# Query softmax sums taken from the attention product in a fused vision block

### Which function is being tuned?

```python
# tokenizer: depthwise 3x3 conv, projection 64 -> 256, gelu, rms norm  -> h
q = softmax(heads(x @ Wq + bq), axis=-1)      # 16 heads of 16, x = layernorm(h)
k = softmax(heads(x @ Wk + bk), axis=-1)
v = heads(x @ Wv + bv)
k_sum = k.sum(axis=-2, keepdims=True)
d_inv = 1.0 / (q * k_sum).sum(axis=-1, keepdims=True)
context = einsum('bhnd,bhne->bhde', k, v)
y = einsum('bhnd,bhde->bhne', q, context) * d_inv + q
h = h + (y @ Wo + bo)
# feed-forward: layernorm, ternary w1 (256 -> 1024), gelu, layernorm, ternary w2 (1024 -> 256), residual
h = h + ffn(layernorm(h))
```

### What was edited?

The matrix `kv` that the queries are multiplied by gets eight more columns for each half, with a one where the row belongs to the head (`head_columns`). The product then gives the softmax sum of each head beside its denominator, for queries that are not yet scaled. The numerator and the denominator both carry the unscaled query, so their ratio is what it was; one reciprocal of twice the width inverts both, and GpSimd scales the queries with the second half (`normalise_q`) after the product and before it adds them. `head_sums` and `invert_sums` are called for the 8 key groups alone. The output bias is loaded as two single rows (partitions 0 and 32), ahead of the last piece of the input; the large weights wait for that piece. The lists of calls of all engines are reordered throughout; of that, only a sample is shown.

```diff
-    CC = P + HH
+    CC = P + 2 * HH
-        rden = sb("rden", [P, T, KH, HH])
+        rden = sb("rden", [P, T, 2, KH, HH])
...
                 load_x(3)
+                for part in (0, 32):
+                    sp.dma_start(bo_rows[part:part + 1, :], bc_in[:, D:2 * D]).then_inc(S["bo_in"], 16)
                 load_x(4)
-                load_rows(1, 3, "bc_in")
+                load_row(b2_bc, 2, "bc_in")
+                sp.wait_ge(S["x_in4"], 16)
                 sp.dma_start(w1n, w1_in.rearrange("p h n -> p (h n)")).then_inc(S["w12_in"], 16)
...
                 def transpose_q(m, h):
                     if h == 0:
-                        pe.wait_ge(S["q_done"], 2 * m + 2)
+                        pe.wait_ge(S["exp_done"], GA + m + 1)
...
+                def normalise_q(m, j):
+                    pool.wait_ge(S["rden_done"], T * m + 2 * j + 2)
+                    e = q_all[:, T * m + 2 * j:T * m + 2 * j + 2, :].rearrange("p t (n d) -> p t n d", d=HD)
+                    r = rden[:, 2 * j:2 * j + 2, 1, :, :].rearrange("p t h n -> p t (h n)").unsqueeze(3).to_broadcast([P, 2, NH, HD])
+                    tt(e, e, r, ALU.mult).then_inc(S["q_done"], 1)
...
                 def add_q(m, j):
                     pool.wait_ge(S["num_done"], T * m + 2 * j + 2)
+                    pool.wait_ge(S["q_done"], 2 * m + j + 1)
...
+                def head_columns():
+                    dve.wait_ge(S["consts"], 1)
+                    for h in range(KH):
+                        ins = copy(kv[:, h, P + HH:CC], mask[:].rearrange("p (n d) -> p n d", d=HD)[:, :, 0])
+                    ins.then_inc(S["head_columns_ready"], 1)
...
                 def invert_den(m, t):
-                    ps = psK[t % 2][:, 0:KH * CC].rearrange("p (h c) -> p h c", h=KH)
                     dve.wait_ge(S["qc_done"], T * m + t + 1)
-                    nc.vector.reciprocal(rden[:, t, :, :], ps[:, :, P:CC]).then_inc(S["rden_done"], 1)
+                    if m > 0:
+                        dve.wait_ge(S["q_done"], 2 * (m - 1) + t // 2 + 1)
+                    nc.vector.reciprocal(rden[:, t, :, :, :].rearrange("p k h n -> p h k n"),
+                                         psK[t % 2][:, 0:KH * CC].rearrange("p (h c) -> p h c", h=KH)[:, :, P:CC].rearrange("p h (k n) -> p h k n", k=2)).then_inc(S["rden_done"], 1)
...
                 def split_out_bias():
                     dve.wait_ge(S["consts"], 1)
-                    dve.wait_ge(S["bc_in"], 16)
-                    ts(out_bias[0:1, :], bo_bc[0:1, :], BROW, None, ALU.mult)
+                    dve.wait_ge(S["bo_in"], 32)
+                    ts(out_bias[0:1, :], bo_rows[0:1, :], BROW, None, ALU.mult)
...
# VectorE's list, start of stage A
                 split_proj_bias()
-                norm_columns()
+                head_columns()
+                split_out_bias()
                 stats_z(0, 0)
                 stats_z(0, 1)
+                epsilons(0)
                 gather_z(0)
-                split_out_bias()
-                epsilons(0)
                 variance_z(0)
...
# GpSimd's list, start of stage B
-                normalise(8, 0)
-                normalise(8, 1)
+                normalise_q(0, 0)
                 add_q(0, 0)
+                normalise_q(0, 1)
                 add_q(0, 1)
```

More of the change, by code:

```diff
@@ L243, in load_x, with load_row @@
                     sp.dma_start(xpad[:, first:XCH[i], :], x[:, first:XCH[i], :]).then_inc(S[f"x_in{i}"], 16)
-                def load_rows(first, last, name):
-                    rows = bc_in[:, first * D:last * D].to_broadcast([P, (last - first) * D])
-                    sp.dma_start(bc[:, first:last, :], rows.rearrange("p (k d) -> p k d", d=D)).then_inc(S[name], 16)
+                def load_row(dst, i, name):
+                    sp.dma_start(dst, bc_in[:, i * D:(i + 1) * D].to_broadcast([P, D])).then_inc(S[name], 16)
                 load_x(0)
@@ L876, in _ @@
                 diagonal(7)
+                gelu_y(0, 0)
+                gelu_y(0, 1)
                 diagonal(8)
@@ L909, in _ @@
                 norm_z(2, 3)
+                take_xT(1, 0)
+                take_xT(1, 1)
                 gelu_y(4, 0)
@@ L959, in _ @@
                 norm_z(7, 2)
+                exps(5)
                 norm_z(7, 3)
@@ L989, in _ @@
                 gelu_g(0, 1)
+                gelu_g(0, 2)
                 square_g(0, 1)
-                gelu_g(0, 2)
                 high_g(0, 1)
                 gelu_g(0, 3)
+                gelu_g(0, 4)
                 take_yT(1, 0)
+                high_g(0, 2)
                 take_yT(1, 1)
-                high_g(0, 2)
-                gelu_g(0, 4)
+                square_g(0, 2)
+                square_g(0, 3)
                 high_g(0, 3)
-                square_g(0, 2)
+                gelu_g(0, 5)
                 high_g(0, 4)
-                square_g(0, 3)
                 square_g(0, 4)
-                gelu_g(0, 5)
+                square_g(0, 5)
                 gelu_g(0, 6)
-                square_g(0, 5)
+                take_qT(2, 0)
+                gelu_g(0, 7)
+                take_qT(2, 1)
                 square_g(0, 6)
-                take_qT(2, 0)
-                take_qT(2, 1)
-                gelu_g(0, 7)
                 exps(11)
@@ L1016, in _ @@
                 high_g(0, 5)
+                high_g(0, 6)
                 high_x2(1, 0)
                 high_x2(1, 1)
-                high_g(0, 6)
                 high_g(0, 7)
                 gelu_g(1, 0)
+                high_g(1, 0)
+                square_g(1, 0)
                 gelu_g(1, 1)
-                high_g(1, 0)
+                square_g(1, 1)
+                high_g(1, 1)
                 gelu_g(1, 2)
+                take_yT(2, 0)
+                take_yT(2, 1)
+                high_g(1, 2)
                 gelu_g(1, 3)
-                high_g(1, 1)
-                square_g(1, 0)
-                high_g(1, 2)
-                take_yT(2, 0)
-                square_g(1, 1)
-                take_yT(2, 1)
+                gelu_g(1, 4)
+                high_g(1, 3)
+                square_g(1, 2)
+                square_g(1, 3)
                 take_qT(3, 0)
-                high_g(1, 3)
+                square_g(1, 4)
+                gelu_g(1, 5)
                 take_qT(3, 1)
-                square_g(1, 2)
-                gelu_g(1, 4)
-                gelu_g(1, 5)
-                square_g(1, 3)
-                square_g(1, 4)
                 gelu_g(1, 6)
@@ L1323, in _ @@
                 add_square(1, 7)
+                normalise_q(3, 0)
+                add_q(3, 0)
                 residual(2)
-                add_q(3, 0)
+                normalise_q(3, 1)
                 add_q(3, 1)
+                add_square(2, 1)
                 power_g(1)
-                add_square(2, 1)
                 add_square(2, 2)
@@ L1436, in invert_sums @@
                     dve.wait_ge(S["hsum_done"], i + 1)
-                    if i >= 2:
-                        dve.wait_ge(S["k_done"] if i - 2 < GA else S["q_done"], 2 * (i - 2 if i - 2 < GA else i - 2 - GA) + 2)
+                    need(dve, S["k_done"], 2 * (i - 2) + 2)
                     nc.vector.reciprocal(rs[:, i % 2, :], sm[:, i % 2, :]).then_inc(S["rs_done"], 1)
@@ L1671, in _ @@
                 low_xT(0, 0)
[L1672 removed]
                 low_xT(0, 1)
                 stats_z(2, 0)
+                split_weights()
+                variance_z(1)
+                convolve(3, 3)
                 stats_z(2, 1)
                 epsilons(2)
+                convolve(3, 4)
                 gather_z(2)
[L1678 to L1680 removed]
+                convolve(3, 5)
                 variance_z(2)
[L1682 removed]
+                top(0, 0)
                 convolve(4, 0)
[L1684 removed]
+                convolve(4, 1)
+                top(0, 1)
                 shift(0, 0)
[L1686 removed]
                 stats_z(3, 0)
+                shift(0, 1)
+                stats_z(3, 1)
                 low_xT(1, 0)
[L1689 to L1690 removed]
+                gather_z(3)
+                low_xT(1, 1)
                 epsilons(3)
[L1692 to L1693 removed]
                 convolve(4, 2)
[L1695 removed]
                 variance_z(3)
+                convolve(4, 3)
                 head_sums(0)
[L1698 to L1699 removed]
                 top(1, 0)
@@ L1702, in _ @@
                 shift(1, 0)
+                low_xT(2, 0)
                 top(1, 1)
+                shift(1, 1)
                 stats_z(4, 0)
-                shift(1, 1)
+                low_xT(2, 1)
+                convolve(4, 4)
+                stats_z(4, 1)
+                convolve(4, 5)
+                gather_z(4)
                 epsilons(4)
-                stats_z(4, 1)
-                convolve(4, 3)
-                gather_z(4)
-                convolve(4, 4)
                 low_xT(3, 0)
-                convolve(4, 5)
                 variance_z(4)
+                top(2, 0)
                 head_sums(1)
```

(70 more changed lines are left out.)

376 lines of the change are left out of this document (173 added, 203 removed).

### What did one profiled run look like?

One profiled execution on the slowest core, in us unless ns is written; L12 is line 12 of the kernel. 1 busy time (PEld: TensorE's weight loads), 2 busy tenths in 40 slices (PEclk: granted clock), 3 DMA queues, 4 the chain that ended last, 5 costly groups with the idle time before them and its releaser, 6 DMA issues.

```text
span 245.6 us, 4117 instructions; the slowest of 8 cores (239.0 to 245.6 us)
## 1 busy us (share of the span) xinstructions
PE 211.8 (86%) x1362; PEld 159.0 (65%) x1362; DVE 210.3 (86%) x455; ACT 161.3 (66%) x301; POOL 150.3 (61%) x147
## 2 busy tenths in 40 slices
PE   0895986749999999998898999999988999797990
PEld 0472544637888888887777666865867467653870
DVE  2833999779989989995779799999998799999975
ACT  2560867698799878115334899998867496769600
POOL 5071674263785894753506998979659958366640
PEclk9999795897999999999999999999999799999977
DMA  7899500000000000000000000000110001100013
GB/s 104 135 186 243 207 4 0 0 1 3 0 0 4 1 0 3 0 0 0 3 0 4 0 0 0 3 0 0 47 43 4 0 0 43 43 3 3 3 47 125
DMA packets 4394, 7.73 MB, mean 31 GB/s; under 512 B 530, under 2 KB 2964, under 8 KB 4116
## 3 DMA queue, kind: packets, MB, share of 16 engines
q1 hardware_dynamic: 4224, 7.44, 12.4%
q10 hardware_dynamic: 148, 0.02, 0.1%
HBM read 5.36 MB, written 2.10 MB: 30 GB/s over the span
## 4 chain that ended last, share of the span: by engine, by line
PE 40%; DVE 32%; issue 9%; DMA 5%; ACT 5%; SPq 3%; POOL 3%; DVEq 0%; POOLq 0%; ACTq 0%
PE psM L357 11%; PE psK L348 11%; DVE late L1583 7%; DVE e_keys L1573 6%; DMA bc<-in_bc 5%; PE psX L326 3%; PE psP L486 3%; SPq L243 2%; PE psM L496 2%; POOL late L1186 2%; PE psM L348 2%; DVE y L1612 2%; DVE conv L1380 2%; DVE stB L1535 2%; DVE conv L1605 2%
## 5 line engine op out<-in xcount | busy, mean ns | idle before, releaser
L1186 POOL TENSOR_TENSOR late<-late,e_keys 128x512 f32<-128x512 f32 x23 | 33.4, 1452 | 11.5 <-ACT e_keys L854 9.0
L496 PE MATMUL psM<-w2T,xn 128*128 128x256 f16 x128 | 30.6, 282 | 2.9 <-DVE e_keys L1573 1.6
L841 ACT ACTIVATE late<-psP,b1c,gelu_scale 128x512 f32<-128x512 f32 x32 | 24.4, 775 | 12.3 <-PE psP L486 9.4
L1573 DVE SCALAR_TENSOR_TENSOR e_keys<-late,g2c,xn 128x512 f16<-128x512 f32 x32 | 30.8, 976 | 1.5 <-ACT xn L848 1.5
L496 PE MATMUL psM<-w2T,e_keys 128*128 128x256 f16 x128 | 30.6, 282 | 0.0
L357 PE MATMUL psM<-xn,e_keys 128*128 128x256 f32 x128 | 29.0, 379 | 0.0
L348 PE MATMUL psK<-wqk_hi,xT_hi 128*128 128x256 f16 x80 | 23.4, 292 | 2.7 <-DVE wqk_lo L1634 2.7
L357 PEld LDWEIGHTS psM<-xn,e_keys 128*128 128x128 f32 x128 | 23.7, 190 | 3.0
L348 PE MATMUL psK<-wqk_lo,xT_hi 128*128 128x256 f16 x80 | 23.3, 292 | 0.0
L348 PE MATMUL psK<-wqk_hi,xT_lo 128*128 128x256 f16 x80 | 23.3, 291 | 0.0
L1147 POOL TENSOR_TENSOR e_keys<-e_keys,rs 128x512 f32<-128x512 f32 x16 | 17.7, 1123 | 8.8 <-DVE rs L1439 8.8
(11 more groups left out here) (184 smaller groups left out, 569.7 us busy)
## 6 DMA issues: line engine op xcount, KB each, us to landing
late<-in_w SPq DMA_DIRECT2D x2, 1024.0 KB, 16.5
out<-y SPq DMA_DIRECT2D x6, 256.0 KB, 2.2
xpad<-in_x SPq DMA_DIRECT2D x3, 264.0 KB, 13.0
late<-in_wqk SPq DMA_DIRECT2D x1, 512.0 KB, 11.5
out<-y SPq DMA_DIRECT2D x4, 128.0 KB, 1.8
late<-in_last SPq DMA_DIRECT2D x1, 384.0 KB, 12.8
proj<-in_proj SPq DMA_DIRECT2D x1, 256.0 KB, 4.0
bc<-in_bc SPq DMA_DIRECT2D x1, 256.0 KB, 13.3
```

The lines of the kernel that those rows point to most:

```text
L496: ins = mm(psM[t // 2][:, (t % 2) * D:(t % 2 + 1) * D], ga[:, c % HB, t * P:(t + 1) * P], w2T[:, c, :], start=(c == 0 and t % 2 == 0 and g ...
L841: fn(g[:, c % GB, :], psP[c % 2][:], ACT.Gelu, scale=gelu_scale[:], bias=b1c[:, c:c + 1]).then_inc(S["g_done"], 1)
L1186: tt(s12[:, 1, :], s12[:, 1, :], sq[:, c % SB, :], ALU.add).then_inc(S["sum_done"], 1)
L1573: stt(g_lo[:, c % HB, :], g[:, c % GB, :], g2c[:, c:c + 1], g_hi[:, c % HB, :], ALU.mult, ALU.subtract).then_inc(S["glo_done"], 1)
```

### How long did it take before?

| | before |
|---|---|
| median of 3 runs | 244.95 us |
| the profiled execution, its own time | 247.35 us |
| span of its slowest core | 245.6 us |
| spans of the 8 cores | 239.0 to 245.6 us |
| TensorE matmul busy | 211.8 us (86%) |
| VectorE busy | 210.3 us (86%) |
| ScalarE busy | 161.3 us (66%) |
| GpSimd busy | 150.3 us (61%) |
| chain that ended last | TensorE 40%, VectorE 32%, issue 9%, DMA 5%, ScalarE 5%, GpSimd 3% |

### Faster or slower?

Slower: a run takes 1.6% more time than it did.

The changed kernel is slower: 249.64 us (median of 4 runs, 248.61 to 252.87) against 244.69 us for the kernel before in the same comparison (243.78 to 245.28). The ratio is 1.0162, with a 95% interval of 1.0127 to 1.0197. The ratios with intervals leave out executions in which one die ran longer at a lower clock than the other, the profiled one among them, so they are not the quotients of the medians (here 1.020). On a second chip both were slower and nearer to each other: 253.39 against 251.81 us, ratio 1.0067 (1.0001 to 1.0132).

The account below looks back on a forecast made before the run. The prediction took VectorE and TensorE to bound the kernel together where the change acts. Its terms, 2.5 + 2.5 - 0.5 = 4.5 us, took 244.95 to about 240.5 us, with a range of 236.5 to 244.3 us.

Parts of the forecast that it names:

- one sentence on the other side: Every round's path to the feed-forward: scaling behind the product adds four times 2.25 us, giving about 249 us; chance of slower 0.10.
- The 6 us taken from VectorE are worth 2.5 us in the second stage: Second stage: most of the VectorE work removed lies there; 2.5 us won, close to TensorE's idle time there.
- the 1 us that was allowed for all additions: VectorE: wider denominator reciprocals and two small copies add an estimated 1 us against the 6.95 us removed.
- TensorE's idle time of 3.07 us: Between 140 and 200 us: work taken from VectorE comes back only until TensorE binds, which has 3.07 us idle.
- In the first round the shorter path and the later scaling nearly cancel; 0.5 us lost: First round: earlier transposes of the queries nearly cancel GpSimd's scaling before adding, 2.25 us in a round; 0.5 us lost.
- The spread bias load costs 5.8 us, of which 2.5 come back: Start: VectorE's 5.8 us bias wait should go, but the convolution's inputs and the projection then bind; 2.5 us won.

### Why was the prediction wrong?

The prediction was 240.5 us, 4.5 us faster; the kernel became slower, with a ratio of 1.0162 (medians 249.64 against 244.69 us). Its one sentence on the other side, 249 us because the scaling lengthens every round and TensorE cannot take up what VectorE lost, came out near the measured time. The direction of its argument held, but the closeness of the number is in part luck: it had four equal losses of 2.25 us, and measured were 2.2 and 1.3 us lost in the first two stretches, 2.9 won in the third and 2.8 lost in each of the next two.

**The main cause.** The second stage, from the first transposed queries to the last output tile, takes 132.6 us instead of 126.3 on core 0, and 132.0 instead of 126.3 over the medians of the cores. On core 0 TensorE is idle in it for 15.6 instead of 11.6 us, and its busy work takes 117.0 instead of 114.7 us at a mean granted clock of 0.95 instead of 0.97. Moving the softmax sums into the attention product is what costs it: it puts GpSimd's scaling between the product and the addition that TensorE waits for. With that move alone, old loads and old order kept, the stage took 134.7 us and the kernel 3.6% more than before (interval 2.85 to 4.34%). A kernel on the same chip that kept the sums on VectorE in the old order had a stage of 129.2 us (median of the cores), with no more idle TensorE than before and a second round of 23.8 us instead of 28.1. The new loads and the new order win part back: on that chip the changed kernel with only its tail in the old order stands at 1.74% (1.18 to 2.30%).

**The 6 us taken from VectorE are worth 2.5 us in the second stage.** This is the step that failed: that stage, for which the sum had 2.5 us won and 0.5 lost, lost 5.7 us. VectorE hardly gained there: it is busy for 115.5 us after and 116.3 before (medians of the cores), and for 117.7 on core 0. Of the 6.95 us of sums and reciprocals only three quarters, 5.2 us, lay in that stage. The denominators' reciprocals grew from 242 to 347 ns, 1.7 us for the 16 and not within the 1 us that was allowed for all additions, and the 32 instructions that split the gelu's output into a low half grew from 977 to between 1018 and 1045 ns, 1.3 to 2.2 us. And TensorE's idle time of 3.07 us was no stock to draw on: it came of single waits for other engines, and TensorE has 3.5 us more of it in the whole stage now.

**In the first round the shorter path and the later scaling nearly cancel; 0.5 us lost.** This term saw the right path and sized it too small, and the sum had nothing for the same path in the later rounds. The stretch from the first transposed queries to the first residual addition grew from 12.1 us to 13.7 at the full clock, and to 14.3 on core 0, where the clock was low for part of it. GpSimd's four operations in series take 4.9 us there; before, both halves of the queries were scaled while GpSimd had nothing else to do. Through the second addition 3.5 us are lost (3.0 where the clock stayed up), and a kernel with the scaling left out loses only 1.0 us there, so 2.0 to 2.5 are the scaling's. In the old order the same stretch takes 40.6 us with the scaling ahead of the addition, 37.4 with it behind (on a second chip) and 35.9 in the kernel before (36.0 on that second chip), at the full clock and with equal work on GpSimd: there 3.2 of the 4.7 us lost are the cost of the place, not of the work, and the second round loses more than the first (2.9 against 1.8 us).

**The spread bias load costs 5.8 us, of which 2.5 come back.** On core 0 the bias was ready 6.7 us earlier but VectorE's next convolution started only 0.8 us earlier (21.11 instead of 21.94 us). GpSimd's new list begins with centring the query and key weights and waits 10.3 us for their load, and VectorE's statistics wait for GpSimd in turn; on core 6 VectorE even waits 5.4 us for the single rows. By the end of the first stage the lead is 1.5 us (median of the cores, 107.5 instead of 109.0), 0.7 on a second chip. That term was right in sign and about 1 us too large.

**What the sum left out: the clock.** TensorE's granted clock is at the lower of its two levels (1.2 instead of 2.4 GHz) for 14 us of the second stage on core 0, before for 8. With the sums moved in the old order, TensorE stands 2.12 us for GpSimd in the second round. On six cores the clock falls after it, the matmuls right behind take 0.42 instead of 0.27 us, and the round takes 28.0 to 28.4 us; on the two where it stays at 1.00 the round takes 26.7. So a stop cost up to 1.7 us on top of its length, but not every time. The section TensorE: Matmul & The Clock Gate, "What's actually happening", of the Trainium skill states that the low clock is the array's default and that activity releases it; the falls behind these stops agree. Of the 6.3 us of core 0, 2.3 are longer busy time, of which 0.55 is work moved into the stage; how the rest divides between the clock and the wider products was not measured.

**What stays open.** The scaling is not all of it. Leaving it out of the changed kernel brought the second addition 2.5 us forward, yet the stage ended no earlier, but took 134.9 us: in the last round of core 0 TensorE waits 1.9, 1.3 and 1.2 us for VectorE with or without it, and the clock was lower (0.92). Putting it behind the addition in the new order made the kernel 4% slower than before, although the first stretch shrank to 13.0 us. Giving the tail its old order moved the loss into the window ahead (31.7 instead of 28.8 us) and left the ratio at 1.0174. No kernel had the whole new order with the sums left on VectorE, so what that order costs or wins by itself in the changed kernel is not shown. Whether some order can turn the freed VectorE time into time for the kernel was not settled, nor where the 4.5 us come from that the old order still loses with the addition first (130.8 against 126.3 us).

### What carries over to other kernels?

Work that is taken from a busy engine is a gain only if the dependency it leaves behind is no longer than before: here a scaling that ran ahead of its use on a half-idle engine became two steps between a product and its transposes. Price the path first and the load second, and in every round: here the second round lost more than the first in the old order. When a stop of TensorE is added, allow for the slower matmuls that can follow it (up to 1.7 us behind a stop of 2.12 us here). Count freed time only in the stage where it lies, and look at several cores before calling a busy time changed. And when one wait is removed at the start, look for what the next engine in line waits for before counting it.

### What did the runs show of the hardware that was not expected?

An instruction of VectorE that reads two tensors from the on-chip memory stretches beside GpSimd. On core 0 of the changed kernel the same instruction takes 0.74 us with GpSimd idle and 1.76 us when GpSimd starts one just ahead of it:

```profile
143.58 0.74 DVE L1588 SCALAR_TENSOR_TENSOR e_keys<-late,g2c,xn 128x512 f16<-128x512 f32 x1
...
144.74 1.31 POOL L1193 TENSOR_TENSOR late<-late,e_keys 128x512 f32<-128x512 f32 x1 [1.63 <-ACT e_keys L858]
144.85 1.76 DVE L1588 SCALAR_TENSOR_TENSOR e_keys<-late,g2c,xn 128x512 f16<-128x512 f32 x1
```

SBUF — State Buffer, "SBUF: two separate sides", of the Trainium skill calls the port pair that VectorE and GpSimd share an exclusive lock, held for a whole instruction. Waiting out the rest of GpSimd's 1.31 us and then taking 0.74 would make 1.94 us, against the 1.76 measured, so the rows agree roughly. The mean of the 32 such instructions follows where GpSimd's work is put: 977 ns before, 962 with the scaling of the queries left out (cores 0 to 3), 1018 to 1045 in the changed kernel, and 1128 to 1163 with the same scaling put behind the additions. So moving work on GpSimd is not free for VectorE.

The three other chips granted less than the full clock for parts of the dense first stage, on one of them on cores 4 to 7 alone. In the kernel before on the second chip, core 4 had 0.81 from 101 to 116 us with TensorE busy for 13.6 of the 15 us, though it had 1.00 from 90 to 100 us with TensorE busy throughout. The first chip showed 1.00 from 60 to 110 us, with TensorE busy for 49.2 of the 50 us on core 0. TensorE: Matmul & The Clock Gate, "Seeing it yourself", of the Trainium skill states a current limit of 13/16 of the clock once three cores of a die run dense matmuls, held while the load lasts. The level of 0.81 agrees with it; that it came in stretches, and on the first chip not at all, does not. The kernel before took 251 to 255 us on those chips instead of 245, so each ratio is taken within one chip.
